# Attention and ternary feed-forward on eight cores: the order of queues at three stage boundaries

### What is the reference?

```python
def _L0_attn_ref(inputs, W_qk, W_v, W_out, ...):      # 16 heads of 64, l = 2048, D = 1024
    qk = inputs @ W_qk / D ** C
    q, k = split(heads(qk));  q, k = _layernorm(q, ...), _layernorm(k, ...)
    v = inputs @ W_v / sqrt(D)
    exp_A = exp(q k^T / DIM) * tril
    out = (exp_A / exp_A.sum(-1)) @ v
    return out @ W_out / sqrt(HEADS * DIM)

def _L0_ffn_ref(x, w_gate, w_up, w_down):             # 1024 -> 4096 -> 1024
    # _bitlinear: activations rounded to 8 bits per row, weights to -1, 0, 1 by mean |w|
    gate = silu(_bitlinear(x, w_gate))
    up = _bitlinear(x, w_up)
    return _bitlinear(gate * up, w_down)

x = x + _layernorm(_L0_attn_ref(_layernorm(x), ...))
x = x + _layernorm(_L0_ffn_ref(_layernorm(x), ...))
```

### What was edited?

- `behind = (2, 0)`: in the first sequence the first q and k projection runs two tiles behind V; in the second, as before, with it. VectorE, ScalarE, GpSimd and SyncE follow with the same lag.
- At the start the first two norm transposes are issued behind two x tiles instead of behind all first loads; the sums and the centring of the first four pieces of W_qk move into the first two turns of the loop.
- The first two norm transposes of the second sequence are issued ahead of the stores of the first one's last two x1 tiles, instead of behind all stores.
- The first feed-forward tile's loads, statistics, norm, quantisation and transpose move into the last 8 of the 288 units of the second sequence. Its norm is kept in x1 slot 3 (`xln` shares its place with `xres`).
- The first 7 loads of 8-bit weights are issued one after every second out-projection tile instead of all 7 after the first.

```diff
+    xln_ = lambda t: x1_(3) if t == 0 else xln[:]
+    behind = (2, 0)
 # SyncE
             if s == 0:
-                for tt in range(4):
-                    load_x(tt)
-                    if tt == 1:
-                        for m in range(4):
-                            load_piece(m)
+                load_x(0)
+                load_x(1)
+                turn_norm(0)
+                turn_norm(1)
+                load_x(2)
+                load_x(3)
+                for m in range(4):
+                    load_piece(m)
                 ...
-            else:
-                y.wait_ge(op_t, NT)
-            turn_norm(s * NT)
-            turn_norm(s * NT + 1)
-            for tt in range(NT + 1):
+            for tt in range(NT + 1 + lag):
                 ...
-                if tt:
-                    turn_z(rno(s, 0, tt - 1))
+                if tt > lag:
+                    turn_z(rno(s, 0, tt - 1 - lag))
                 ...
+                if s == 1 and V == NU - 8:
+                    store_w8(95)
+                    for t in range(3):
+                        y.dma_start(x1_(t), s_x1[t * 128:(t + 1) * 128, :]).then_inc(d_x1[t % 4], 16)
+                if s == 1 and V == NU:
+                    turn_x(0)
                 ...
             else:
-                store_w8(95)
-                y.wait_ge(d_x1st[0], 16)
-                y.dma_start(x1_(0), s_x1[0:128, :]).then_inc(d_x1[0], 16)
+                y.dma_start(x1_(3), s_x1[3 * 128:4 * 128, :]).then_inc(d_x1[3], 16)
             for k in range(s * NT, (s + 1) * NT):
+                if k == NT - 2:
+                    y.wait_ge(op_t, NT)
+                    turn_norm(NT)
+                    turn_norm(NT + 1)
                 y.wait_ge(op_v, k + 1)
                 y.dma_start(s_x1[k * 128:(k + 1) * 128, :], outst(k)).then_inc(d_x1st[k % 3], 16)
                 ...
-        for i, n in enumerate((176, 176, 160)):
-            y.wait_ge(d_x1st[i], n)
-        for t in range(1, 4):
-            y.dma_start(x1_(t), s_x1[t * 128:(t + 1) * 128, :]).then_inc(d_x1[t % 4], 16)
-        for T in range(-1, TT_ALL + 2):
+        for T in range(TT_ALL + 2):
                 ...
+                if k + 4 == NT:
+                    for i, n in enumerate((176, 176, 160)):
+                        y.wait_ge(d_x1st[i], n)
 # ScalarE
                 if s == SEQ - 1 and tt == 0:
                     for i in range(3):
                         a.wait_ge(d_pst[i], 16 * 32)
-                    for i in range(7):
-                        load_w8(i)
+                if s == SEQ - 1 and tt % 2 == 0 and tt < 14:
+                    load_w8(tt // 2)
 # VectorE
-        for m in range(4):
-            piece_sums(m)
         ...
+                if s == 0 and tt < 2:
+                    piece_sums(2 * tt)
+                    piece_sums(2 * tt + 1)
         ...
+                if s == 1 and V == NU - 4:
+                    x_stats(0)
+                if s == 1 and V == NU - 3:
+                    x_norm(0)
+                if s == 1 and V == NU - 2:
+                    for i in range(3):
+                        v.wait_ge(d_pst[i], 16 * 32)
+                    x_quant(0)
         ...
-        x_stats(0)
-        x_norm(0)
-        x_quant(0)
 # TensorE
-            for tt in range(NT):
+            lag = behind[s]
+            for tt in range(NT + lag):
+                if tt >= NT:
+                    project(s, 0, tt - lag, range(8))
+                    continue
                 ...
-                project(s, 0, tt, range(8))
+                if tt >= lag:
+                    project(s, 0, tt - lag, range(8))
```

More of the change, by code:

```diff
@@ L297, in load_w, with turn_x @@
             y.dma_start(wslot(gi), wtiles[gi % 96][1]).then_inc(d_w[gi % 4], 16)
+        def turn_x(t):
+            y.wait_ge(xq_v, t + 1)
+            if t >= 2:
+                y.wait_ge(gu_t, 8 * (t - 1))
+            y.dma_start(xqT[:, t % 2 * 1024:(t % 2 + 1) * 1024].rearrange("p (c q) -> p c q", q=128),
+                        xqb[:], transpose=True).then_inc(d_xt, 16)
         def store_w8(k):
@@ L385, in sync_program @@
                             outf[:, (k % 2) * 1024:(k % 2 + 1) * 1024]).then_inc(d_out[k % 2], 16)
+                if k + 4 == NT:
+                    for i, n in enumerate((176, 176, 160)):
+                        y.wait_ge(d_x1st[i], n)
                 if k + 4 < TT_ALL:
                     y.dma_start(x1_(k), s_x1[(k + 4) * 128:(k + 5) * 128, :]).then_inc(d_x1[k % 4], 16)
[L388 to L394, removed]
+            if 0 <= T < TT_ALL - 1:
+                turn_x(T + 1)
             if 0 <= T < TT_ALL:
@@ L416, in act_program @@
         for s in range(SEQ):
-            for tt in range(NT):
+            lag = behind[s]
+            for tt in range(NT + lag):
+                if tt >= NT:
+                    square(rno(s, 0, tt - lag))
+                    continue
                 if s == 0 and tt == 0:
@@ L423, in act_program @@
                              AF.Copy, scale=1.0 / 32).then_inc(val_a, 1)
-                square(rno(s, 0, tt))
+                if tt >= lag:
+                    square(rno(s, 0, tt - lag))
                 if s == 0 and tt == 3:
@@ L652, in x_norm @@
             v.wait_ge(rs_g, root_no["x"])
-            did(v.tensor_scalar(xln[:], x1_(t), mvx[:, 0:1], mvx[:, 3:4], ALU.subtract, ALU.mult))
+            did(v.tensor_scalar(xln_(t), x1_(t), mvx[:, 0:1], mvx[:, 3:4], ALU.subtract, ALU.mult))
             after()
-            did(v.reduce_max(mvx[:, 4:5], xln[:], AX.X, apply_absolute_value=True))
+            did(v.reduce_max(mvx[:, 4:5], xln_(t), AX.X, apply_absolute_value=True))
             after()
@@ L666, in x_quant @@
         def x_quant(t):
-            did(v.tensor_scalar(xi16[:], xln[:], mvx[:, 7:8], shiftp, ALU.mult, ALU.add))
+            did(v.tensor_scalar(xi16[:], xln_(t), mvx[:, 7:8], shiftp, ALU.mult, ALU.add))
             after()
@@ L745, in vec_program @@
         ln_norm(0, 1)
-        for m in range(4):
-            piece_sums(m)
         for s in range(SEQ):
-            for tt in range(NT + 1):
-                if tt >= 3:
-                    qk_evac(rno(s, 0, tt - 3))
+            lag = behind[s]
+            for tt in range(NT + 1 + lag):
+                if tt >= 3 + lag:
+                    qk_evac(rno(s, 0, tt - 3 - lag))
                 if tt + 2 < NT:
                     ln_stats(s, tt + 2)
-                if 1 <= tt:
-                    z_stats(rno(s, 0, tt - 1))
+                if tt > lag:
+                    z_stats(rno(s, 0, tt - 1 - lag))
                 if tt + 2 < NT:
                     ln_norm(s, tt + 2)
-                if 1 <= tt:
-                    z_make(rno(s, 0, tt - 1))
+                if tt > lag:
+                    z_make(rno(s, 0, tt - 1 - lag))
+                if s == 0 and tt < 2:
+                    piece_sums(2 * tt)
+                    piece_sums(2 * tt + 1)
                 if tt in ptile:
@@ L1008, in pool_program @@
         root(mvn(1)[:, 3:4], mvn(1)[:, 2:3])
-        for m in range(4):
-            centre(m)
         for s in range(SEQ):
-            for tt in range(NT + 1):
+            lag = behind[s]
+            for tt in range(NT + 1 + lag):
                 if tt + 2 < NT:
                     root(mvn(tt)[:, 3:4], mvn(tt)[:, 2:3])
-                if tt:
+                if tt > lag:
                     root(statq[:, 16:24], statq[:, 8:16], 8)
+                if s == 0 and tt < 2:
+                    centre(2 * tt)
+                    centre(2 * tt + 1)
                 if tt in ptile:
@@ L1040, in pool_program @@
                     centre(ptask[s][V])
+                if s == 1 and V == NU - 4:
+                    root(mvx[:, 3:4], mvx[:, 2:3])
             if s == 0:
@@ L1049, in pool_program @@
                 root(mvk(tt)[:, 3:4], mvk(tt)[:, 2:3])
-        for t in range(-1, TT_ALL + 2):
+        for t in range(TT_ALL + 2):
             if t >= 2:
```

### What did one profiled run look like?

The page is one execution under the profiler, slowest core; times in us unless marked ns, Lnnn a source line. Parts: engine busy times, 40 slices in busy tenths (PEclk is TensorE's granted clock), DMA queues, the critical chain, the costliest instruction groups (busy, mean ns, idle before and its releaser), DMA issues.

```text
span 2648.2 us, 41639 instructions; the slowest of 8 cores (2626.3 to 2648.2 us)
## 1 busy us (share of the span) xinstructions
PE 2290.5 (86%) x13826; PEld 1016.0 (38%) x13826; DVE 1681.1 (63%) x2997; ACT 911.2 (34%) x1027; POOL 571.7 (22%) x509
## 2 busy tenths in 40 slices
PE   4687787786777777786699999999999999999997
PEld 2233333332333333342244444444444444444443
DVE  4667778546768877645455655656566565655654
ACT  1167788732257777752111111111111111111110
POOL 3445455222445554322000000000000000000000
PEclk9799899578888999768799999999999999999999
DMA  8756656786557776778412221222212222221321
GB/s 177 155 146 158 170 156 177 201 206 190 150 136 189 185 177 176 234 182 297 133 41 54 54 68 44 68 52 56 65 44 68 52 61 52 56 68 41 72 44 40
DMA packets 389817, 311.03 MB, mean 117 GB/s; under 512 B 315368, under 2 KB 335848, under 8 KB 388072
## 3 DMA queue, kind: packets, MB, share of 16 engines
q1 hardware_dynamic: 384424, 289.49, 42.1%
q10 hardware_dynamic: 1728, 12.58, 1.5%
q0 software_dynamic: 3456, 6.29, 1.5%
HBM read 192.94 MB, written 46.14 MB: 90 GB/s over the span
## 4 chain that ended last, share of the span: by engine, by line
PE 47%; DVE 22%; issue 10%; POOL 7%; DMA 5%; ACT 5%; SPq 2%; DVEq 1%; POOLq 0%; ACTq 0%
PE pS L840 23%; PE pU L840 20%; POOL statq L985 5%; ACT pball L440 4%; DVE tf L677 3%; PE pT L840 3%; DMA s_x<-outst 2%; DVE zb L534 2%; DVE statq L527 2%; DVE yb L715 2%; DMA ln1a<-lntb 1%; DVE mvx L655 1%; SPq L288 1%; DVE bn L493 1%; DVE msum L555 1%
## 5 line engine op out<-in xcount | busy, mean ns | idle before, releaser
L840 PE MATMUL pS<-w,xqT 128*128 128x512 fp8e4 x4096 | 899.8, 381 | 47.8 <-DMA xqT<-xqb 34.7
L440 ACT ACTIVATE pball<-pS,cols 128x1024 bf16<-128x1024 f32 (+1 forms) x576 | 595.0, 1066 | 106.0 <-PE pU L840 101.6
L840 PEld LDWEIGHTS pS<-w,xqT 128*128 128x128 bf16 x4096 | 399.6, 98 | 543.1 <-issue 71.2
L468 ACT ACTIVATE slb<-pS,cols 128x512 f32<-128x512 f32 x256 | 175.9, 687 | 1139.3 <-PE pS L840 1139.3
L677 DVE SCALAR_TENSOR_TENSOR tf<-pS,cols,slb 128x512 f32<-128x512 f32 x256 | 191.9, 750 | 449.9 <-ACT slb L468 439.0
L840 PE MATMUL pU<-w,tqT 128*128 128x512 fp8e4 x2048 | 449.0, 380 | 7.5 <-DMA tqT<-tqb 7.5
L840 PE MATMUL pU<-vall,pball 128*128 128x65 bf16 x4352 | 268.4, 208 | 62.7 <-POOL pball L1036 42.4
L985 POOL TENSOR_TENSOR mv<-mv,nhalf 128x1 f32<-128x1 f32 x64 | 57.1, 892 | 1172.9 <-DVE mv L711 1059.6
L985 POOL TENSOR_TENSOR statq<-statq,nhalf 128x8 f32<-128x8 f32 x128 | 246.4, 1925 | 259.0 <-DVE statq L529 250.8
L840 PEld LDWEIGHTS pU<-w,tqT 128*128 128x128 bf16 x2048 | 200.7, 98 | 250.8 <-issue 10.4
L840 PEld LDWEIGHTS pU<-vall,pball 128*128 128x128 bf16 x4352 | 193.9, 106 | 225.3 <-issue 218.5
(11 more groups left out here) (104 smaller groups left out, 1708.2 us busy)
## 6 DMA issues: line engine op xcount, KB each, us to landing
wst<-wg SPq DMA_DIRECT2D x64, 512.0 KB, 4.6
wst<-wu SPq DMA_DIRECT2D x64, 512.0 KB, 4.5
wst<-wd SPq DMA_DIRECT2D x64, 512.0 KB, 4.9
xin<-x_in SPq DMA_DIRECT2D x32, 512.0 KB, 4.6
pw<-wqk SPq DMA_DIRECT2D x32, 512.0 KB, 4.9
xres<-x_in SPq DMA_DIRECT2D x32, 512.0 KB, 6.2
s_x<-outst SPq DMA_DIRECT2D x32, 512.0 KB, 4.1
x1b<-s_x SPq DMA_DIRECT2D x32, 512.0 KB, 3.9
```

What stands on the lines that cost most here:

```text
L440: a.activation(used(pbuf(N)), used(scb(N)[:]), AF.Exp, bias=mbias, scale=1.0 / 64).then_inc(exp_a, 1)
L468: a.activation(slb[:, (n % 2) * 512:(n % 2 + 1) * 512], gub(n)[:, 0:512], AF.Silu, scale=sgate(t)).then_inc(si_a, 1)
L840: return t.matmul(out_ap, lhsT, rhs, start=start, stop=stop, tile_position=tp, skip_group_check=True)
```

### How fast was the old version?

| | before |
|---|---|
| median of 3 runs | 2652.18 us |
| the profiled execution's own time | 2649.8 us |
| its span on the slowest core | 2648.2 us (cores: 2626.3 to 2648.2) |
| PE (TensorE matmul) busy | 2290.5 us, 86% |
| DVE (VectorE) busy | 1681.1 us, 63% |
| ACT (ScalarE) busy | 911.2 us, 34% |
| POOL (GpSimd) busy | 571.7 us, 22% |
| mean granted TensorE clock, by core | 0.926 to 0.933 |
| chain that ended last | PE 47%, DVE 22%, issue 10%, POOL 7%, DMA 5%, ACT 5% |

### Did it help?

The edit saved 1.1% of the run time.

The changed kernel takes 2621.32 us, the median of 4 runs (2620.6 to 2622.34), beside 2651.74 us before (2651.1 to 2652.58). The ratio is 0.9885, with a 95% interval of 0.9868 to 0.9902: 30 us faster, inside the forecast range of 2596 to 2630 and short of the 39 us that the sum promised. The profiled execution took 2620.78 us and its slowest core, core 5 as before, spans 2619.2 us (all cores: 2605.8 to 2619.2; before 2626.3 to 2648.2).

The account below looks back on a forecast made before the run. The prediction took the change to act where TensorE stands still between stages, its work inside them unchanged. Terms of 23 + 6 + 6 + 2 = 37 us, plus about 2 us, gave 39 us: 2613 us, range 2596 to 2630.

Parts of the forecast that it names:

- The gap, shortened until it ends with attention's last eviction: Switch to feed-forward: with the first tile transposed during attention, TensorE waits only for the out-projection's last ScalarE eviction; 23 us.
- Pacing the seven weight loads: Out-projection before feed-forward: paced loads give back some of the waits for evictions, though bytes stay the same; estimated 6 us.
- The change of sequence: Switch to the second sequence: transposes move ahead of the stores, so V's last wait is an eviction; 6 us.
- The start: Kernel start: V's first transpose and W_v come sooner, 3 us, less the cost of two late projections; 2 us.
- The slow restart of TensorE behind the long gap: First feed-forward matmuls: TensorE restarts slowly after the long gap, 10 matmuls in 4.42 us; about 2 us more.
- The way to a slower kernel: Queues waiting inside attention delay attention-output transposes, lower feed-forward clock eats the rest; some 45 us lost, near 2660 us; slower 0.02.

### Why the prediction held, and which of its terms missed

The main cause of the gain is the first feed-forward tile. Before, VectorE began that tile's statistics only behind the last output tile of attention, at 1258.7 us on core 5, and had it quantised at 1266.0; its transpose stood in SyncE's queue behind the last stores and three x1 loads until 1269.8, beside 5 MB of weight loads, and the first matmul followed at 1280.0. TensorE stood still for 34.9 us (median of cores). With that tile made in attention's last units and nothing else changed, the gap fell to 12.1 us, the stage from the second out-projection to the first feed-forward matmul from 104.2 to 82.9 us, and the kernel became 17 us faster (ratio 0.9936, 0.9916 to 0.9957).

The measured 30 us lie inside the forecast range, and the main mechanism was right; but the sum gave 39 us. Term by term, with the medians of cores:

- **The gap, shortened until it ends with attention's last eviction: forecast 23 us, measured 19.6 us** (34.9 to 15.3). The mechanism was right: the wait that ends last is the last eviction (ScalarE's copy of TensorE's result out of PSUM), and with the early tile alone the gap shrank by 22.8 us. But the prediction took that eviction's time from the trace before, and with paced loads it comes later relative to the matmuls: on core 5 it waited 4.54 us for an earlier store to land. Without pacing the gap is 12.2 us.
- **Pacing the seven weight loads: forecast 6 us, measured 6.1 us in the out-projection itself** (69.5 to 63.4), of which the larger gap takes about 3 back: putting the seven loads together again lengthens the stage by 4.3 us net, and the kernel by some 8 us (ratio 0.9919 against 0.9885, intervals that touch). The reason is the time that stores take to land while weights load. Only three output slots exist, so an eviction waits for the store three tiles before. The stores that core 5 issued from 1185 to 1215 us and from 1225 to 1250 us, before:

```profile
s_x<-outst SPq DMA_DIRECT2D x5, 512.0 KB, 16.1
...
s_x<-outst SPq DMA_DIRECT2D x7, 512.0 KB, 3.5
```

and after:

```profile
s_x<-outst SPq DMA_DIRECT2D x7, 512.0 KB, 9.4
...
s_x<-outst SPq DMA_DIRECT2D x6, 512.0 KB, 8.9
```

The last number is the median time to landing. While the seven loads ran together, a store took 16.1 us, and TensorE waited up to 5.68 us for an eviction; behind them it took 3.5 us. Paced loads make it about 9 us throughout: the waits in the middle shrink, and the last eviction, which sets the gap, waits longer. For the second stretch every core shows it: 3.3 to 4.3 us before, 8.0 to 10.4 us after, and 3.4 to 4.4 us when only four loads run in the stage. With three of the seven loads moved behind it, the stage took 72.6 us instead of 78.0, with a gap of 12.1 us. The page "DMA: Bandwidth & Descriptors" of the Trainium skill says under "Queues, rings and completion order" that each DMA engine takes turns between the queues that have work for it, a packet at a time; the landing times agree with that, as a store on SyncE's queue takes 16.1 us while ScalarE's queue loads weights, and 3.5 us behind them.
- **The change of sequence, V waiting for an eviction instead of a transpose behind all stores: forecast 6 us, measured 5.2 us** (89.0 to 83.8). With the two transposes put back behind the stores the stage takes 89.2 us again, and the wait of TensorE goes from 14.17 us behind an eviction to 20.06 us behind the transpose.
- **The start, with V sooner and two projections later: forecast a gain of 2 us, measured none, rather a loss of about 1 us** (first scores at 150.4 to 150.9 us in three kernels with the old start, 151.6 to 153.1 us in four with the new one). This is the step that failed. The prediction looked at when V starts, which is indeed 11 us sooner (33.1 to 22.3). But that head start is gone at V's twelfth tile, where TensorE waits some 10 us for a transposed norm in every kernel. With the lag of two tiles V goes on from there at 116.2 us, and at 116.0 us when the loads have their old order and V starts at 33.1; before it was 122.7 us. So by then the early transposes bring nothing, and the lag some 6.5 us. The lag then costs that much: from there to the first scores it takes 35.2 us instead of 28.2, as the two late projections stand alone and each waits for VectorE's z tile, the normalised q and k of an earlier projection (1.36 and 2.34 us on core 5), of which one comes every 6.7 us. With the start as before the kernel took the same time (ratio 0.9891). The wait at the twelfth tile, core 5 of the changed kernel:

```profile
97.72 4.32 POOL L1055 DMA_DIRECT2D woa<-wout  x8
...
105.11 9.68 SPq L285 DMA_TRANSPOSE qkeven<-zb  x1
...
115.49 4.36 SPq L279 DMA_TRANSPOSE ln1a<-lntb  x1
...
120.71 5.01 PE L867 MATMUL pS<-wva,ln1a 128*128 128x512 bf16 x16 [11.96 <-DMA ln1a<-lntb]
```

Two transposes hold SyncE's queue for 9.68 and 4.36 us, where one takes 1.2 us at other times, right behind eight loads of W_out. That these loads are the cause is not tested.
- **The slow restart of TensorE behind the long gap: forecast 2 us, measured none.** The feed-forward part took 1365.8 us before and 1366.3 after. Behind a gap of 12.8 us the clock is down too: 0.70 of full speed in the first 10 us behind the gap of before, 0.81 behind the new one. By these two rows the shorter gap gives back about 1 us, an estimate (10 us times 0.11), and that is less than the row's scatter.
- **Not foreseen: what the early tile seems to cost attention.** The second sequence's stage took 529.7 us before, and 531.5 to 534.5 us in the seven kernels with the early tile, 532.0 us with that tile alone. It is one profile against seven, so the size is uncertain. Part of it is in the trace of core 5. The tile's root sits on GpSimd ahead of the last masks and waits for x1's load and statistics:

```profile
1167.98 0.69 DVE L512 BATCH_NORM_STATS2 bn6x<-x1b 128x6 f32<-128x512 f32 x1 [7.00 <-DMA x1b<-s_x]
...
1169.99 0.56 POOL L1017 TENSOR_TENSOR mvx<-mvx,nhalf 128x1 f32<-128x1 f32 x1 [20.53 <-DVE mvx L667]
1170.51 2.85 POOL L1070 TENSOR_TENSOR pball<-pball,tri 128x256 bf16<-128x256 bf16 x3
...
1171.32 0.60 PE L867 MATMUL pU<-vall,pball 128*128 128x65 bf16 x8 [1.87 <-POOL pball L1070]
```

In the kernel before, TensorE waited 1.22 us for masks at this place; after, 1.87, 0.48 and 0.62 us. That is 1.8 us more. No run put this root elsewhere, so that it is the cause is read from the trace and not tested, and the rest of the growth is not attributed.

The terms measured add up to 19.6 + 6.1 + 5.2 - 1.0 for the start - 2.5 for the second sequence - 1.2 for two stages that nothing touched, 26.2 us, beside 25.8 us by which the median core's span fell and 29.0 us by which the slowest one's did. The kernel's 30 us is that of the slowest core. The way to a slower kernel that the prediction named, with waits inside attention holding back the transposes of the attention output and some 45 us lost, did not come: on no core of the changed kernel does an out-projection matmul wait for a transpose. Nor did the granted clock in feed-forward move; it is 1.00 from 1300 to 2600 us in both kernels.

What stays open: moving three weight loads out of the stage shortened it by 5.4 us and the kernel not at all (ratio 0.9883), and undoing the early norm transposes cost 5.4 us in its stage and 10 us in the kernel. Stage lengths of single profiles don't carry to the time of the slowest of eight cores one to one.

### What carries over to other kernels?

When a phase starts late on a transfer that stands in an in-order queue, ask first how early its input exists: here one tile, quantised at 1176 instead of 1266 us, cleared two thirds of a 35 us gap, with no faster transfer at all. Price the gap down to the next wait that ends, and then ask whether another part of the same change moves that wait. Follow a head start to the next wait in the same stage before you count it: here 11 us at V's first tile were gone at its twelfth. And read landing times by stretch: a median over the whole out-projection hides that a store took 16.1 us in one part and 3.5 us in the other.

### What did the runs show of the hardware?

Transfers on different queues slow each other: on core 5 a 512 KB store on SyncE's queue took 16.1 us to land while ScalarE's queue loaded 7 MB at once, about 9 us while the same loads were spread, and 3.5 us behind them. The rows are the changed kernel from 1235 to 1253 us and the kernel before from 1260 to 1280 and from 1264.5 to 1276.5 us; the last three numbers are the granted clock, the DMA share and GB/s:

```profile
1235.00:1253.00 18.00, 5.33 (x22) 2.13 (x20) 10.65 (x22) 4.82 (x4) 5.08 (x4) 0.69 0.93 321
...
1260.00:1280.00 20.00, 0.00 (x0) 0.01 (x1) 4.33 (x12) 0.00 (x0) 0.55 (x1) 0.50 0.98 352
...
1264.50:1276.50 12.00, 0.00 (x0) 0.00 (x0) 1.30 (x2) 0.00 (x0) 0.00 (x0) 0.50 1.01 409
```

The DMA share is near 1 in all three rows, while the rate runs from 321 to 409 GB/s. The Trainium skill, page "DMA: Bandwidth & Descriptors", section "Specifications", gives a limit of about 358 GB/s of HBM traffic for a core; the mean over 20 us, 352, lies below it, but the 12 us inside it ran at 409, so for a stretch of that length the measurement, which is above the page's figure, decides. The last two rows show the clock at 0.50, the lower of its two levels, after 15 us and more without matmuls.
